# One phase for the constants, the context's keys and values and the first queries

## The chip, the cores and the metric
One core of a Trainium2 chip runs the whole program in one launch. Times are device microseconds of that core, the median of 3 runs for the kernel before. TensorE's granted clock is given as a share of 2.4 GHz: 1.00 is 2.4 GHz, 0.50 is 1.2 GHz.

## The reference
Two decoder layers, each a gated cross attention and a gated mixture of experts. The input `x` is 16 batches of 256 rows of 128; the context is 16 batches of 1601 rows of 128. With `g` the two gates, cut to what matters here:

```
h = layernorm(x)
q, k, v = h @ wq + bq, ctx @ wk + bk, ctx @ wv + bv        # 16 heads of 8
x = x + tanh(g_xattn[layer]) * attention(q, k, v, side input, mask) @ wo ...
x = x + tanh(g_ffn[layer])   * experts(layernorm(x))
```

The keys and values of both layers depend on the context alone. The queries of layer 0 depend on `x` alone. Layer 1's mask hides, in these data, all keys before key tile 9 in all of its 256 rows; the kernel tests this on the chip and then takes a shorter attention for layer 1 and stores fewer of its keys. What the change touches is all ahead of the first attention: the gates, the mask test, the projections of keys, values and layer-0 queries, and nothing of the sums themselves.

## The kernel before
`build` (L2352) calls one function after the other. Each opens a `Chip` (L86), which holds its buffers and semaphores and, at its end, closes the block and lets SyncE clear the semaphores (L102); so a phase begins only after the one before has ended on all engines and its DMAs have landed.

`constants` (L123): SyncE loads the gates and the mask (1.6 MB). VectorE turns the mask to zeros and ones (L165), takes the minimum over early and late keys (L168, L169), and subtracts (L171). A matmul with a column of ones (L182) adds the 256 results over the partitions and VectorE compares the sum with 256 (L173): `late_only`. GpSimd makes the identity, ScalarE the tanh of the gates.

`context_phase` (L186): eight passes over two batches each (`looped`: the first and last pass are written out, the six between are a hardware loop). Per batch `b` and layer `l`, TensorE makes keys transposed, 128 x 1601, in four matmuls (L283), then two chunks of values in matmuls of 128 x 256 per key tile (L289): eight key tiles after layer 0's keys, five after layer 1's. Keys are kept as a sum of three bf16 parts: ScalarE rounds the highest from PSUM (L307), VectorE takes the rest (L329), ScalarE rounds the middle (L309), GpSimd subtracts for the lowest (L265). VectorE moves the values out of PSUM (L338). The keys fill four PSUM banks, the two slots of `v_ps` the other four, so a layer's keys wait for VectorE's rest of the layer before (`rest_made`, L281), and a chunk of values for the chunk two back (`v_out`, L287). SyncE stores the parts in DRAM (L226, L230), in an order written out by hand, and ScalarE's queue fetches the context of two batches later (L313).

`queries_phase` (L348): loads all of `x` (2 MB, L378), takes the mean and variance of all 32 row tiles (L395 to L404), and then, in eight groups of 512 rows: normalise (VectorE, L409), four transposes (TensorE, L458), copy to SBUF (ScalarE, L436), the product with `wq` (L469), bias and scale (VectorE, L421), three bf16 parts (L447, L427, L449, L415) and six stores of 128 KB each into `q_stack` (SyncE, L384). Then the first attention begins, with its loads at L993.

Of the kernel before, what the change touches and what calls it, by code (L numbers as in the profile page):

```python
# [29 lines left out]
P = 128  # L30
# [22 lines left out]
CH = 512  # L53
# [69 lines left out]
def constants(nc, kept, w):  # L123


    ident, gates, late_only = kept["ident"], kept["gates"], kept["late_only"]
# [3 lines left out]
    with ExitStack() as ctx:  # L130
        c = Chip(nc, ctx, "const")
        loaded, cleared, made, done = c.sem("loaded"), c.sem("cleared"), c.sem("made"), c.sem("done")
        mask_in, hidden_made, none_made, path_made, summed = (
            c.sem(n) for n in ("mask_in", "hidden_made", "none_made", "path_made", "summed"))
        raw = c.sb("raw_gates", [P, 4])
        mask, hidden = c.sb("mask", [P, QT, S2], I32), c.sb("hidden", [P, QT, S2])
        none_early, none_late, fits = c.sb("none_early", [P, QT]), c.sb("none_late", [P, QT]), c.sb("fits", [P, QT])
        ones, sum_ps = c.sb("ones", [P, 1]), c.ps("sum_ps", [P, BANK])
        with nc.Block() as block:
            @block.sync  # L140
            def _(sp):

                for n, g in enumerate((w["g_xattn"], w["g_ffn"])):
                    sp.dma_start(raw[:, 2 * n:2 * n + 2], g.partition_broadcast(P)).then_inc(loaded, 16)
                sp.dma_start(mask[:], w["mask1"].rearrange("(t p) k -> p t k", p=P)).then_inc(mask_in, 16)

            @block.gpsimd
            def _(pool):
                nc.gpsimd.memset(ones[:], 1.0).then_inc(cleared, 1)
                nc.gpsimd.memset(ident[:], 0.0).then_inc(cleared, 1)  # L150
                pool.wait_ge(cleared, 2)
                nc.gpsimd.affine_select(out=ident[:], in_=ident[:], compare_op=ALU.not_equal, fill=1.0,
                                        base=0, pattern=[[-1, P]], channel_multiplier=1).then_inc(made, 1)
                pool.wait_ge(made, 1)

            @block.scalar
            def _(act):
                act.wait_ge(loaded, 32)
                nc.scalar.activation(gates[:], raw[:], ACT.Tanh).then_inc(done, 1)
                act.wait_ge(done, 1)  # L160

            @block.vector
            def _(dve):
                dve.wait_ge(mask_in, 16)
                nc.vector.tensor_scalar(hidden[:], mask[:], 0.0, 1.0, ALU.is_equal, ALU.mult).then_inc(hidden_made, 1)  # L165
                dve.wait_ge(hidden_made, 1)

                nc.vector.tensor_reduce(none_early[:], hidden[:, :, 0:LATE * P], AX.X, ALU.min)  # L168
                nc.vector.tensor_reduce(none_late[:], hidden[:, :, LATE * P:], AX.X, ALU.min).then_inc(none_made, 1)  # L169
                dve.wait_ge(none_made, 1)  # L170
                nc.vector.tensor_tensor(fits[:], none_early[:], none_late[:], ALU.subtract).then_inc(path_made, 1)  # L171
                dve.wait_ge(summed, 1)
                nc.vector.tensor_scalar(late_only[:], sum_ps[0:1, 0:1], float(S), None, ALU.is_equal).then_inc(path_made, 1)  # L173
                dve.wait_ge(path_made, 2)

            @block.tensor
            def _(pe):
                pe.wait_ge(cleared, 2)
                pe.wait_ge(path_made, 1)

                for qt in range(QT):
                    last = nc.tensor.matmul(sum_ps[0:1, 0:1], ones[:], fits[:, qt:qt + 1], start=(qt == 0), stop=(qt == QT - 1))  # L182
                last.then_inc(summed, 1)


def context_phase(nc, kept, w, k_stack, v_rows):  # L186

# [3 lines left out]
    with ExitStack() as ctx:  # L191
# [8 lines left out]
        v_ps = c.ps("v_ps", [P, 2, 4, 2 * P])  # L200
        weights_in, zeroed = c.sem("weights_in"), c.sem("zeroed")
# [6 lines left out]
        VC = -(-KT // 4)  # L208
        kview = k_ps[:].rearrange("p a b -> p (a b)")[:, 0:S2]
        HALVES = ((0, 2 * BANK), (2 * BANK, S2))  # L210

        with nc.Block() as block:
            @block.sync
            def _(sp):
                for l in range(2):
                    sp.dma_start(wk[:, l, :], w[f"wk{l}"]).then_inc(weights_in, 16)
                    sp.dma_start(wv[:, l * P:(l + 1) * P], w[f"wv{l}"]).then_inc(weights_in, 16)
                    sp.dma_start(bk[:, l:l + 1], w[f"bk{l}"]).then_inc(weights_in, 16)
                    sp.dma_start(bv[:, l * P:(l + 1) * P], w[f"bv{l}"].partition_broadcast(P)).then_inc(weights_in, 16)
                for s in range(2):  # L220
                    sp.dma_start(ctx_t[:, s, :], w["ctx_t"][s]).then_inc(ctx_in[s], 16)

# [10 lines left out]
                late_only = sp.value_load(kept["late_only"][0:1, 0:1], min_val=0, max_val=1)  # L233

                def two_batches(i, _):
                    for s in range(2):
# [6 lines left out]
                        with sp.If(late_only == 1):  # L243
                            store_keys(b, s, 1, LATE)
                            store_values(b, s, 1, LATE)
                        with sp.Else():
                            store_keys(b, s, 1, 0)
                            store_values(b, s, 1, 0)

                looped(sp, 0, B // 2, two_batches)  # L250
                for s in range(2):
                    sp.wait_ge(k_stored[s], B // 2 * 2 * 3 * 16)
                    sp.wait_ge(v_stored[s], B // 2 * 2 * 16)

            @block.gpsimd
            def _(pool):

                nc.gpsimd.memset(v_stage[:], 0.0).then_inc(zeroed, 1)

                def two_batches(i, _):  # L260
# [10 lines left out]
            def _(pe):  # L271
                pe.wait_ge(weights_in, 8 * 16)

                def two_batches(i, _):
                    for s in range(2):
                        b = i * 2 + s
                        pe.wait_ge(ctx_in[s], i * 16 + 16)
                        for l in range(2):
                            for h in range(2):
# [4 lines left out]
                                last.then_inc(k_made, 1)  # L284
                            for v in range(2 * l, 2 * l + 2):

                                pe.wait_ge(v_out, held(b * VC + v - 1))  # L287
                                for kt in range(4 * v, min(4 * v + 4, KT)):
                                    last = nc.tensor.matmul(v_ps[0:width(kt), v % 2, kt % 4, :],  # L289
# [6 lines left out]
            def _(act):  # L296
                act.wait_ge(weights_in, 8 * 16)

                def two_batches(i, ends):
                    for s in range(2):  # L300
                        b = i * 2 + s
                        for l in range(2):
                            if l == 0:
                                act.wait_ge(k_stored[s], i * (2 * 3 * 16))
                            for h, (n0, n1) in enumerate(HALVES):
                                act.wait_ge(k_made, (b * 2 + l) * 2 + h + 1)
                                nc.scalar.activation(part[s][l][0][:, n0:n1], kview[:, n0:n1], ACT.Identity, bias=bk[:, l:l + 1]).then_inc(high_made, 1)  # L307
                            act.wait_ge(rest_made, (b * 2 + l) * 2 + 2)
                            nc.scalar.copy(part[s][l][1][:], rest[l][:]).then_inc(mid_made, 1)  # L309
                        if not ends:  # L310
# [7 lines left out]
            def _(dve):  # L318
                dve.wait_ge(weights_in, 8 * 16)
                dve.wait_ge(zeroed, 1)  # L320

                def two_batches(i, _):
                    for s in range(2):
                        b = i * 2 + s
                        for l in range(2):
                            dve.wait_ge(low_made, held(b * 2 + l - 1))
                            for h, (n0, n1) in enumerate(HALVES):
                                dve.wait_ge(high_made, (b * 2 + l) * 2 + h + 1)
                                nc.vector.scalar_tensor_tensor(out=rest[l][:, n0:n1], in0=kview[:, n0:n1], scalar=bk[:, l:l + 1],  # L329
                                                               in1=part[s][l][0][:, n0:n1], op0=ALU.add, op1=ALU.subtract).then_inc(rest_made, 1)  # L330
                            for v in range(2 * l, 2 * l + 2):
                                dve.wait_ge(v_made, b * VC + v + 1)
# [4 lines left out]
                                for k in range(2):  # L337
                                    last = nc.vector.tensor_tensor(  # L338
                                        v_stage[0:m, s, k, :, 4 * v:4 * v + n, :].rearrange("p g k c -> p k g c"),
                                        v_ps[0:m, v % 2, 0:n, k * P:(k + 1) * P].rearrange("p k (g c) -> p k g c", g=NG),  # L340
# [5 lines left out]


def queries_phase(nc, kept, w, layer, x_rows, q_stack):  # L348

    ident = kept["ident"]
    NX = 4
    TPX = NT // NX
    with ExitStack() as ctx:
        c = Chip(nc, ctx, f"queries{layer}")
        wq, bq = c.sb("wq", [P, P]), c.sb("bq", [P, 1])
        x_in, normed = c.sb("x_in", [P, NT, P]), c.sb("normed", [P, NT, P])
        stats, moments = c.sb("stats", [P, NT, 6]), c.sb("moments", [P, NT, 2])  # L360
        deviation, inverse = c.sb("deviation", [P, NT]), c.sb("inverse", [P, NT])
        x_t = c.sb("x_t", [P, 2, CH])
        scaled, rest = c.sb("scaled", [P, 2, CH]), c.sb("rest", [P, 2, CH])
        part = c.sb("part", [P, 2, 3, CH], BF16)
        t_ps, q_ps = c.ps("t_ps", [P, 2, BANK]), c.ps("q_ps", [P, 2, BANK])
        weights_in = c.sem("weights_in")
        x_loaded = [c.sem(f"x_loaded{n}") for n in range(NX)]
        stats_made, moments_made, var_made, root_made, inverse_made, normed_made = (
            c.sem(n) for n in ("stats_made", "moments_made", "var_made", "root_made", "inverse_made", "normed_made"))
# [2034 lines left out]
```

## Time and profile before

| what | us |
|---|---|
| median of 3 runs | 2916.56 (2915.02 to 2916.75) |
| the profiled execution | 2925.22, its span 2922.8 |
| constants, to the first load of the context phase | 16.16 |
| context phase, to the first load of the queries phase | 205.11 |
| queries phase, to the first load of the attention | 71.94 |
| first attention to the end | 2629.6 |

The first three stages take 293.21 us, a tenth of the span. Times in the rows are counted from the span's start.

### The profile page before, as it was taken

Reading aid. Unit: us, or ns where it says so; the run is one execution under the profiler, and the core shown is the slowest. Engines: PE = TensorE matmul, PEld = TensorE weight load, DVE = VectorE, ACT = ScalarE, POOL = GpSimd, SP = SyncE. Lnnn points to the kernel's source line nnn. Section 1 sums busy time; section 2 is a strip of 40 time slices with the busy share of each in tenths; the row PEclk is TensorE's granted clock in tenths of the full one; section 3 lists DMA queues with packets and bytes.
Section 4 is the critical chain, followed back from the end, with each engine's and each line's share of the span. In section 5 each row is a group of like instructions: output and inputs, shape, how many; then the busy total and the mean of one; then the engine's idle time right before and its main releaser. Section 6 shows DMA issues by size and latency. Waiting matters only on the chain. (4 is left out here: it accounts for less than half of the span.)

```text
span 2922.8 us, 78228 instructions
## 1 busy us (share of the span) xinstructions
PE 2525.2 (86%) x30119; PEld 1681.7 (58%) x30119; DVE 2250.3 (77%) x4695; ACT 2025.9 (69%) x2825; POOL 1585.9 (54%) x984
## 2 busy tenths in 40 slices
PE   6982499999999999999999999848853999999566
PEld 4651377777777777777777777637741233333255
DVE  4764599999899999999999999675665887885365
ACT  3552598989898989898989898617741466667221
POOL 3550577777777777777777777427731110110064
PEclk9995699999999999999999999959975799999678
DMA  5994543234423443334233432031144432220313
GB/s 185 311 299 118 122 86 84 72 75 87 85 67 77 87 84 74 74 85 88 73 73 83 88 74 50 7 93 53 52 113 112 78 63 62 55 54 13 95 39 93
DMA packets 268960, 261.94 MB, mean 90 GB/s; under 512 B 73657, under 2 KB 246297, under 8 KB 268569
## 3 DMA queue, kind: packets, MB, share of 16 engines
q1 hardware_dynamic: 256368, 229.66, 32.5%
q0 software_dynamic: 7168, 14.69, 1.8%
q10 hardware_dynamic: 5056, 12.61, 1.4%
q8 instruction: 240, 3.93, 0.6%
q14 instruction: 128, 1.04, 0.1%
HBM read 184.96 MB, written 71.33 MB: 88 GB/s over the span
## 5 line engine op out<-in xcount | busy, mean ns | idle before, releaser
L1114 POOL TENSOR_TENSOR attention_prob<-attention_prob,attention_side 128x1024 f32<-128x1024 f32 x512 | 1119.4, 2188 | 368.0 <-ACT attention_prob L1207 367.6
L1245 DVE CUSTOM_DVE_ANT_0 attention_prob<-attention_s_ps,attention_away 128x1602 f32<-128x1602 f32 x512 | 934.2, 1825 | 122.3 <-PE attention_s_ps L1157 111.6
L1207 ACT ACTIVATE attention_prob<-attention_prob,attention_lowest 128x1602 f32<-128x1602 f32 x512 | 836.9, 1634 | 140.5 <-DVE attention_lowest L1245 135.0
L1167 PE MATMUL attention_t_ps<-ident,attention_prob 128*128 128x128 f32 (+1 forms) x6656 | 868.6, 278 | 5.3 <-POOL attention_prob L1114 5.3
L1167 PEld LDWEIGHTS attention_t_ps<-ident,attention_prob 128*128 128x128 f32 (+1 forms) x6656 | 717.2, 141 | 203.3 <-issue 182.3
L1218 ACT COPY attention_turned_sb<-attention_t_ps 128x512 f32<-128x512 f32 x1024 | 543.3, 581 | 53.6 <-PE attention_t_ps L1167 40.7
L1260 DVE TENSOR_TENSOR attention_turned_sb<-attention_t_ps,attention_side_t 128x512 f32<-128x512 f32 (+1 forms) x640 | 438.4, 685 | 57.3 <-PE attention_t_ps L1167 57.1
L1181 PE MATMUL attention_o_ps<-attention_turned_sb,attention_values 128*8 128x128 f32 x13312 | 459.5, 273 | 0.0
L1181 PEld LDWEIGHTS attention_o_ps<-attention_turned_sb,attention_values 128*8 128x8 f32 x13312 | 311.5, 89 | 77.0 <-ACT attention_turned_sb L1218 37.1
L809 ACT ACTIVATE attention1late_prob<-attention1late_b_ps 128x1024 f32<-128x1024 f32 (+1 forms) x256 | 261.8, 1023 | 124.9 <-PE attention1late_b_ps L747 119.7
L846 DVE CUSTOM_DVE_ANT_0 attention1late_waste<-attention1late_a_ps,attention1late_away 128x449 bf16<-128x449 f32 x512 | 296.6, 623 | 62.6 <-PE attention1late_a_ps L716 58.7
L1157 PE MATMUL attention_s_ps<-attention_keys,attention_queries 48*128 48x512 bf16 (+1 forms) x2048 | 266.6, 339 | 49.0 <-DMA attention_keys<-k_stack 25.6
L670 POOL COPY attention1late_values<-attention1late_values 128x512 f32<-128x512 f32 x16 | 9.8, 612 | 301.3 <-DMA attention1late_values<-v_rows 301.3
L1987 PE MATMUL experts_h_ps<-experts_rows_t,experts_w_now 128*128 128x128 f32 x896 | 131.1, 291 | 36.4 <-DVE experts_w_now L2247 29.5
L760 PE MATMUL attention1late_o_ps<-attention1late_prob,attention1late_values 128*9 128x256 f32 (+1 forms) x2048 | 159.2, 383 | 1.7 <-ACT attention1late_o_sb L818 0.9
L265 POOL TENSOR_TENSOR context_part<-context_rest,context_part 128x1601 bf16<-128x1601 f32 x32 | 103.5, 3234 | 88.8 <-ACT context_part L309 88.8
L1157 PEld LDWEIGHTS attention_s_ps<-attention_keys,attention_queries 48*128 48x128 bf16 x2048 | 58.5, 94 | 161.8 <-issue 108.2
L2069 ACT ACTIVATE experts_acts<-experts_acts 128x512 f32<-128x512 f32 x112 | 70.5, 630 | 116.8 <-DVE experts_acts L2253 116.8
L1987 PEld LDWEIGHTS experts_h_ps<-experts_rows_t,experts_w_now 128*128 128x128 f32 x896 | 111.6, 196 | 53.8 <-DVE experts_w_now L2247 27.5
L1908 POOL DMA_INDIRECT y_rows<-experts_y_out,experts_target x112 | 111.4, 995 | 49.8 <-DVE experts_y_out L2261 26.1
L1903 POOL DMA_INDIRECT experts_rows_in<-normed_rows,experts_token x112 | 110.5, 986 | 40.2 <-issue 32.6
L2253 DVE TENSOR_TENSOR experts_acts<-experts_h_ps,experts_b_t 128x512 f32<-128x512 f32 x112 | 77.4, 691 | 66.2 <-PE experts_h_ps L1987 39.8
(238 smaller groups left out, 2632.3 us busy)
## 6 DMA issues: line engine op xcount, KB each, us to landing
attention_mask<-in_mask SPq DMA_DIRECT2D x32, 800.5 KB, 5.7
k_stack<-context_part SPq DMA_DIRECT2D x48, 400.2 KB, 6.5
attention_side<-in_side SPq DMA_DIRECT2D x32, 512.0 KB, 4.1
v_rows<-context_v_stage SPq DMA_DIRECT2D x16, 832.0 KB, 5.8
attention_values<-v_rows SPq DMA_DIRECT2D x64, 208.0 KB, 3.6
attention_queries<-q_stack SPq DMA_DIRECT2D x64, 192.0 KB, 4.9
context_ctx_t<-in_ctx_t ACTq DMA_DIRECT2D x14, 800.5 KB, 7.5
attention_keys<-k_stack SPq DMA_DIRECT2D x64, 150.2 KB
```

What stands on the lines that cost most here:

```text
L760: last = nc.tensor.matmul(o_ps[32 * j:32 * j + DH + 1, 0:QT * P], values_1[0:m, b % 2, g, kt, j, :], prob[0:m, t % PRING, j // 2, j % 2, : ...
L809: nc.scalar.activation(prob[0:m, t % PRING].rearrange("p r k q -> p (r k q)"), b_ps[0:m, t % 2].rearrange("p r k q -> p (r k q)"), ACT.Exp ...
L846: nc.vector.tensor_tensor_reduce(waste[:, n % (SLOTS + 1)], a_ps[:, slot_of("unit", n), 0:KEYS], away[:, qt], 1.0, 3e38, ALU.add, ALU.min, ...
L1114: nc.gpsimd.tensor_tensor(prob[:, n % NSLOT, 0:GT * P], prob[:, n % NSLOT, 0:GT * P], side[:, qt], ALU.mult).then_inc(weighted, 1)
L1157: last = nc.tensor.matmul(s_ps[:, half, n0:n1], queries[rows, qt, h, :], keys[rows, h, n0:n1], start=True, stop=True)
L1167: last = nc.tensor.transpose(t_ps[0:m, bank, j * P:(j + 1) * P], prob[:, (step * HG + j) % NSLOT, kt * P:kt * P + m], ident[:])
L1181: last = nc.tensor.matmul(o_ps[32 * j:32 * j + DH, 0:P], values[0:m, g, kt, j * DH:(j + 1) * DH], turned_sb[0:m, n % NPT, j * P:(j + 1) * ...
L1207: nc.scalar.activation(prob[:, n % NSLOT], prob[:, n % NSLOT], ACT.Exp, bias=lowest[:, u:u + 1], scale=-1.0, accum_out=total[:, u:u + 1]). ...
L1218: nc.scalar.copy(turned_sb[0:m, n % NPT], t_ps[0:m, bank_of("chunk", n)]).then_inc(out_by_act, 1)
L1245: nc.vector.tensor_tensor_reduce(prob[:, n % NSLOT].rearrange("p (a k) -> p a k", a=2), s_ps[:, :, 0:HALF], away[:, qt].rearrange("p (a k) ...
L1260: nc.vector.tensor_tensor(turned_sb[0:m, n % NPT].rearrange("p (j q) -> p j q", j=HG), t_ps[0:m, bank_of("chunk", n)].rearrange("p (j q) - ...
L1987: last = nc.tensor.matmul(h_ps[:, n % 2, f * P:(f + 1) * P], w1_now[:, n % W1S, f * P:(f + 1) * P], rows_t[:, g % 2, k * P:(k + 1) * P], s ...
```

## The change
`constants` and `context_phase` no longer run anything. One phase, in what was `queries_phase`, does the work of all three:

- The loads go out in one row on SyncE: the eight of the context's weights, the two of the gates, the two first context batches, `wq` and `bq`, the mask, and `x` in eight loads. TensorE, ScalarE and VectorE wait for ten weights.
- VectorE starts with the mask test. The matmul with ones is gone: SyncE writes the 128 x 2 results to a DRAM row and reads them back as one partition of 256 numbers, and VectorE adds them (`choose_path`), in the first pass after the second layer's `normalise`. SyncE waits for that before its first store.
- GpSimd makes the identity after it has cleared `v_stage`.
- Pass `i` of the context loop also makes the queries of group `i`, in single buffers. Mean and variance (`measure`) stand ahead of the first batch's first rest on VectorE, `normalise` ahead of its second. The square root stands on ScalarE after the first middle part. On TensorE the transposes follow the second batch's first keys (`turn_x`), and the product follows its second keys (`project`). They use the slots of `v_ps` in turn with the value chunks (`PLACE`): the second batch's chunk 1 waits for the copy of the transposes and its chunk 3 for `scaled_made`. ScalarE's highest and middle part, ahead of its next context load, and GpSimd's lowest close the pass, and SyncE's six stores follow the pass's own.

The core of the diff:

```
+                sp.wait_ge(fits_made, 1)
+                sp.dma_start(fits_row, fits[:]).then_inc(fits_out, 16)
+                sp.wait_ge(fits_out, 16)
+                sp.dma_start(fits_in[:], fits_row.rearrange("p t -> (p t)").rearrange("(a n) -> a n", a=1)).then_inc(fits_back, 16)
+                sp.wait_ge(path_made, 1)
...
+                    store_queries(i)
...
+                    pool.wait_ge(q_mid_made, i + 1)
+                    nc.gpsimd.tensor_tensor(q_part[:, 2], q_rest[:], q_part[:, 1], ALU.subtract).then_inc(q_low_made, 1)
...
+                def turn_x(i):
+                    if isinstance(i, int) and i == 0:
+                        pe.wait_ge(ident_made, 1)
+                    pe.wait_ge(normed_made, i + 1)
+                    pe.wait_ge(v_out, i * (2 * VC) + 3)
+                    for j in range(TPC):
+                        last = nc.tensor.transpose(turn_ps[:, j * P:(j + 1) * P], normed[:, j], ident[:])
+                    last.then_inc(turned, 1)
+
+                def project(i):
+                    pe.wait_ge(v_out, i * (2 * VC) + VC + 1)
+                    nc.tensor.matmul(query_ps, wq[:], x_t[:], start=True, stop=True).then_inc(q_made, 1)
...
-                                pe.wait_ge(v_out, held(b * VC + v - 1))
+                                if (s, v) == (1, 1):
+                                    pe.wait_ge(x_t_made, i + 1)
+                                elif (s, v) == (1, 3):
+                                    pe.wait_ge(scaled_made, i + 1)
+                                elif s == 1:
+                                    pe.wait_ge(v_out, b * VC + v)
+                                else:
+                                    pe.wait_ge(v_out, held(b * VC + v - 1))
...
+                def measure(i):
+                    dve.wait_ge(x_loaded, NC * 16)
+                    for j in range(TPC):
+                        last = nc.vector.bn_stats(stats[:, j], x_in[:, one(i), j].rearrange("p a d -> p (a d)"))
...
+                            if (s, l) == (0, 0):
+                                measure(i)
+                            if (s, l) == (0, 1):
+                                normalise(i)
+                                if isinstance(i, int) and i == 0:
+                                    choose_path()
                             dve.wait_ge(low_made, held(b * 2 + l - 1))
...
+                            if (s, l) == (1, 1):
+                                scale(i)
                             for v in range(2 * l, 2 * l + 2):
+                                if (s, v) == (1, 3):
+                                    remainder(i)
```

## Rows read from the trace of the kernel before

**Rows 1.** Five stretches: busy us of each engine (instructions), granted clock, DMA share, GB/s.
```profile
0.00:16.16 16.16, 0.24 (x4) 0.17 (x4) 5.68 (x5) 1.49 (x2) 0.73 (x7) 1.00 0.31 102
40.00:200.00 160.00, 160.00 (x598) 107.42 (x598) 115.81 (x174) 94.12 (x86) 90.87 (x29) 1.00 0.98 310
209.30:213.00 3.70, 0.00 (x0) 0.00 (x0) 1.56 (x4) 1.53 (x1) 2.08 (x1) 0.95 1.00 321
221.27:293.21 71.94, 21.91 (x48) 10.04 (x48) 33.52 (x122) 15.58 (x26) 0.00 (x0) 0.52 0.45 118
...
2080.00:2130.00 50.00, 42.69 (x338) 39.24 (x337) 30.96 (x65) 37.79 (x41) 38.12 (x40) 1.00 0.18 52
```

**Rows 2.** Timeline of the start: start us, us, engine, line, what, idle before.
```profile
1.74 0.43 SPq L145 DMA_DIRECT2D const_mask<-in_mask  x1
9.15 1.83 DVE L165 TENSOR_SCALAR const_hidden<-const_mask 128x3202 f32<-128x3202 int32 x1 [9.15 <-DMA const_mask<-in_mask]
...
19.86 0.91 SPq L221 DMA_DIRECT2D context_ctx_t<-in_ctx_t  x2
...
27.53 5.05 PE L283 MATMUL context_k_ps<-context_ctx_t,context_wk 128*128 128x512 f32 x8 [12.39 <-DMA context_ctx_t<-in_ctx_t]
...
32.66 2.01 DVE L329 SCALAR_TENSOR_TENSOR context_rest<-context_k_ps,context_bk,context_part 128x1024 f32<-128x1024 f32 x2 [17.33 <-ACT context_part L307]
```

**Rows 3.** Timeline of the last batch on TensorE.
```profile
197.88 2.91 PE L283 MATMUL context_k_ps<-context_ctx_t,context_wk 128*128 128x512 f32 x8
200.62 3.67 PE L289 MATMUL context_v_ps<-context_wv,context_ctx_t 128*128 128x256 f32 x16
204.13 2.91 PE L283 MATMUL context_k_ps<-context_ctx_t,context_wk 128*128 128x512 f32 x8
206.88 2.38 PE L289 MATMUL context_v_ps<-context_wv,context_ctx_t 128*128 128x256 f32 x10
```

**Rows 4.** Timeline of the last batch on ScalarE, VectorE and GpSimd.
```profile
199.85 1.75 ACT L307 ACTIVATE context_part<-context_k_ps,context_bk 128x1024 bf16<-128x1024 f32 x2 [0.23 <-PE context_k_ps L283]
203.12 1.53 ACT L309 CAST context_part<-context_rest 128x1601 bf16<-128x1601 f32 x1 [1.51 <-DVE context_rest L329]
...
201.07 2.01 DVE L329 SCALAR_TENSOR_TENSOR context_rest<-context_k_ps,context_bk,context_part 128x1024 f32<-128x1024 f32 x2 [1.42 <-ACT context_part L307]
203.00 2.62 DVE L338 TENSOR_TENSOR context_v_stage<-context_v_ps,context_bv 128x512 f32<-128x512 f32 x4
...
204.73 3.24 POOL L265 TENSOR_TENSOR context_part<-context_rest,context_part 128x1601 bf16<-128x1601 f32 x1 [1.78 <-ACT context_part L309]
```

**Rows 5.** The queries phase by line: busy us, mean ns, idle before and its releaser.
```profile
L469 PE MATMUL queries_q_ps<-queries_x_t,queries_wq 128*128 128x512 f32 x16 | 14.6, 1027 | 0.0
L409 DVE TENSOR_SCALAR queries_normed<-queries_x_in,queries_moments,queries_inverse 128x128 f32<-128x128 f32 x32 | 8.8, 340 | 0.0
L458 PE MATMUL queries_t_ps<-ident,queries_normed 128*128 128x128 f32 x32 | 8.7, 432 | 47.0 <-DVE queries_normed L409 47.0
L395 DVE BATCH_NORM_STATS2 queries_stats<-queries_x_in 128x6 f32<-128x128 f32 x32 | 6.3, 276 | 20.5 <-DMA queries_bq<-in_bq 20.5
L421 DVE TENSOR_SCALAR queries_scaled<-queries_q_ps,queries_bq 128x512 f32<-128x512 f32 x8 | 6.0, 750 | 16.3 <-PE queries_q_ps L469 16.3
...
L439 ACT ACT_TABLE_LOAD x1 | 1.3, 1283 | 10.4 <-PEq L102 10.4
```

**Rows 6.** Timeline of SyncE's queue at the ends of both phases.
```profile
217.40 0.60 SPq L230 DMA_DIRECT2D v_rows<-context_v_stage  x1
...
251.97 38.64 SPq L384 DMA_DIRECT2D q_stack<-queries_part  x48
293.21 0.34 SPq L993 DMA_DIRECT2D attention_wo<-in_wo  x1
```

**Rows 7.** DMA: the queue's packets, MB and share from 221 to 231; context loads, issue to landing.
```profile
q1 hardware_dynamic: 4448, 2.16, 87.0%
...
DMA to landing us min/median/max: 6.8/7.6/9.1
```

More of the change, by code:

```diff
@@ L129, in constants @@
     kept["moments"] = kept["whole_run"].enter_context(nc.sbuf_tensor("kept_moments", [P, NT, 2], F32))
[L130 to L183, printed above, removed]
@@ L186, in context_phase, with queries_phase @@
-def context_phase(nc, kept, w, k_stack, v_rows):
+def context_phase(nc, kept, w, k_stack, v_rows):
+    kept["stacks"] = k_stack, v_rows
+def queries_phase(nc, kept, w, layer, x_rows, q_stack):
+    assert layer == 0 and NC == B // 2
+    ident = kept["ident"]
+    k_stack, v_rows = kept["stacks"]
+    gates, late_only = kept["gates"], kept["late_only"]
+    fits_row = nc.dram_tensor("fits_row", (P, QT), F32).ap()
     with ExitStack() as ctx:
@@ L296, in _, with root, copy_x, highest @@
             def _(act):
-                act.wait_ge(weights_in, 8 * 16)
+                act.wait_ge(gates_in, 32)
+                nc.scalar.activation(gates[:], raw[:], ACT.Tanh).then_inc(gated, 1)
+                act.wait_ge(weights_in, 10 * 16)
+                def root(i):
+                    act.wait_ge(var_made, i + 1)
+                    nc.scalar.activation(deviation[:], deviation[:], ACT.Sqrt).then_inc(root_made, 1)
+                def copy_x(i):
+                    act.wait_ge(turned, i + 1)
+                    nc.scalar.copy(x_t[:], turn_ps).then_inc(x_t_made, 1)
+                def highest(i):
+                    act.wait_ge(scaled_made, i + 1)
+                    act.wait_ge(q_stored, i * (NTERM * 16))
+                    nc.scalar.copy(q_part[:, 0], scaled[:]).then_inc(q_high_made, 1)
+                def middle(i):
+                    act.wait_ge(q_rest_made, i + 1)
+                    nc.scalar.copy(q_part[:, 1], q_rest[:]).then_inc(q_mid_made, 1)
                 def two_batches(i, ends):
@@ L307, in two_batches @@
                                 nc.scalar.activation(part[s][l][0][:, n0:n1], kview[:, n0:n1], ACT.Identity, bias=bk[:, l:l + 1]).then_inc(high_made, 1)
+                            if (s, l) == (1, 0):
+                                copy_x(i)
                             act.wait_ge(rest_made, (b * 2 + l) * 2 + 2)
                             nc.scalar.copy(part[s][l][1][:], rest[l][:]).then_inc(mid_made, 1)
+                            if (s, l) == (0, 0):
+                                root(i)
+                            if (s, l) == (1, 1):
+                                highest(i)
+                                middle(i)
                         if not ends:
@@ L318, in _ @@
             def _(dve):
-                dve.wait_ge(weights_in, 8 * 16)
+                dve.wait_ge(weights_in, 10 * 16)
                 dve.wait_ge(zeroed, 1)
+                dve.wait_ge(mask_in, 16)
+                nc.vector.tensor_scalar(hidden[:], mask[:], 0.0, 1.0, ALU.is_equal, ALU.mult).then_inc(hidden_made, 1)
+                dve.wait_ge(hidden_made, 1)
+                nc.vector.tensor_reduce(none_early[:], hidden[:, :, 0:LATE * P], AX.X, ALU.min)
+                nc.vector.tensor_reduce(none_late[:], hidden[:, :, LATE * P:], AX.X, ALU.min).then_inc(none_made, 1)
@@ new lines, in measure @@
+                def measure(i):
+                    dve.wait_ge(x_loaded, NC * 16)
+                    for j in range(TPC):
+                        last = nc.vector.bn_stats(stats[:, j], x_in[:, one(i), j].rearrange("p a d -> p (a d)"))
+                    last.then_inc(stats_made, 1)
+                    dve.wait_ge(stats_made, i + 1)
+                    dve.nop(nofuse=True)
+                    for j in range(TPC):
+                        last = nc.vector.bn_aggr(moments[:, j], stats[:, j])
+                    last.then_inc(moments_made, 1)
+                    dve.wait_ge(moments_made, i + 1)
+                    nc.vector.tensor_scalar(deviation[:], moments[:, :, 1], EPS, None, ALU.add).then_inc(var_made, 1)
@@ new lines, in normalise @@
+                def normalise(i):
+                    dve.wait_ge(root_made, i + 1)
+                    nc.vector.reciprocal(inverse[:], deviation[:]).then_inc(inverse_made, 1)
+                    dve.wait_ge(inverse_made, i + 1)
+                    for j in range(TPC):
+                        last = nc.vector.tensor_scalar(normed[:, j], x_in[:, one(i), j].rearrange("p a d -> p (a d)"), moments[:, j, 0:1], inverse[:, j:j + 1],
+                                                       ALU.subtract, ALU.mult)
+                    last.then_inc(normed_made, 1)
@@ L322, in two_batches, with scale, remainder @@
+                def scale(i):
+                    dve.wait_ge(q_made, i + 1)
+                    nc.vector.tensor_scalar(scaled[:], query_ps, bq[:], -SCALE, ALU.add, ALU.mult).then_inc(scaled_made, 1)
+                def remainder(i):
+                    dve.wait_ge(q_high_made, i + 1)
+                    nc.vector.tensor_tensor(q_rest[:], scaled[:], q_part[:, 0], ALU.subtract).then_inc(q_rest_made, 1)
                 def two_batches(i, _):
```

169 lines of the change are left out of this document (54 added, 115 removed).

## Prediction
> **What bounds the kernel now.** I read the stages first [rows 1]. In the context phase TensorE is busy 160 of 160 us at clock 1.00: it is the bound, and VectorE (72%), ScalarE (59%) and GpSimd (57%) have room. The reader is also to see the DMA share of 0.98 at 310 GB/s in the same row. In the constants and in the queries phase nothing is the bound: in 71.94 us TensorE is busy 21.91, VectorE 33.52, DMA 0.45, and these are chains of waits. The timelines then give the order. At the start the keys wait for the context's load until 27.53 and VectorE's first rest runs at 32.66 [rows 2]. A batch on TensorE is 2.74 us of keys, 3.51 of values, 2.75 of keys, 2.22 of values, 11.22 in all [rows 3]. Measured from a batch's first key matmul (call it K), ScalarE's highest part starts at K+1.97, VectorE's rest at K+3.19 and is done at K+5.20, the middle part ends at K+6.77, GpSimd's lowest at K+10.09 [rows 4]. The attention's first load goes out at 293.21 [rows 6]; all behind it I take as unchanged, since the same blocks start there from the same DRAM contents. So the sum is the time to that load.
>
> **Start, to the first rest of batch 0 (before 32.66).** The constants' 16.16 us and their block's end go, but their work stays. Loads now leave SyncE from about 0.8 at 0.43 us each, as the mask's did [rows 2]: ten before the context, so the context leaves at about 5.4. It took 7.7 us from issue to first matmul [rows 2], so keys can start at 13. They are made, with two chunks of values, by about 22, at the slow start's pace (5.05 us for eight matmuls), and then wait for VectorE. VectorE now stands behind the mask and `x`. The mask took 7.4 us alone [rows 2]; behind 1.6 MB of context I put it at 18.5; the test's five instructions took 5.68 us [rows 1], so 24.2. `x` leaves last: 2.16 MB needed 87% of ten us [rows 7], so all of it is there at 26. If the queue keeps order, `measure` runs at 26: four statistics at 6.3/32 each, 0.8 us [rows 5], with the aggregates and the waits an estimated 1.6. First rest 27.6. The bounds: with both loads landing early 25.8 (the test decides); with mask and `x` sharing the queue evenly, mask at 25.5, 32.7. I take 27.6, near the order kept, since the context's first load has an earlier landing than a shared queue would give. Change: -5.1.
>
> The round trip by DRAM costs nothing. The row goes out at 24.3 behind `x`, and two small transfers of about 3 us each bring it back by 31. VectorE asks for it only after rest, two chunks (2.62) and `normalise`, at about 34. If it were later, SyncE's first store would be late, and GpSimd's first lowest part only ends at about 38. The removed matmul pair (0.24 us [rows 1]) was on the old chain and is in the 16.16.
>
> **Body, first rest of batch 0 to that of batch 15 (before 201.07-32.66 = 168.41).** Batch 0 to batch 1 takes 11.6: rest and values to 32.2, square root and `normalise` to 34.2, path 0.5, and the next keys want half of the rest behind that, at 36. TensorE has idled 7 us by then and runs slow again for some us, but VectorE's chain covers it. It took 11.4 before.
>
> Then seven passes from second batch to second batch, before 22.42 each. TensorE is the bound, so what it gets is paid in full.
> - Four transposes: 8.7/32 = 0.27 us each at clock 0.50 [rows 5, 1], half of it at 1.00: 0.56.
> - The product: two records in 14.6/8 = 1.83 us at about 0.5, so 0.86 to 0.92; I take 0.86, the pace of the equal key matmuls.
> - Chunk 3's new wait for `scaled_made`. With the transposes in, the second keys start at K+6.8, the product ends at K+10.4, chunk 2 at K+12.2. VectorE does the rest of the second keys first: 3.14 after them to start, 2.01 long, so K+12.0; then `scale`, 0.75 [rows 5], K+12.75. TensorE waits 0.6 us. Queued behind it are chunk 3 and the next batch's keys.
> - Chunk 1's wait for the copy: highest part to K+3.7, transposes turned at K+3.55, copy (0.6) done at K+4.4; wanted at K+5.1. Nothing.
>
> What hides the rest: VectorE gains 33.52/8 = 4.2 us less the lowest part, about 3.5 in a pass where it had 6.2 idle [rows 1]; `measure` runs after chunk 3, and the first rest starts about 0.5 late, which the 1.3 us between its first half and the next keys absorbs. ScalarE gains a root, a copy and two casts, 2 us; highest and middle end 0.4 after its next highest part was wanted, absorbed too. `normalise` (4 x 0.28 [rows 5]) delays the second rest 0.35, and the keys behind it still have 0.3. If any of these covers is short, TensorE waits that much more: bounds 0 and 1.0 us a pass. GpSimd gains about 1.0 (3.24 x 512/1601) where it had 43% idle. SyncE gains six issues of 38.64/48 = 0.8 us [rows 6], 4.8, on top of about 12, in 24.5; the next pass's first key store is not ready earlier than they end.
>
> Per pass 22.42 + 0.56 + 0.86 + 0.6 = 24.5 (bounds 23.8 and 25.5). Body: 11.6 + 7 x 24.5 = 183.1. Change: +14.7 (bounds +10 and +22).
>
> **End, first rest of batch 15 to the attention (before 293.21-201.07 = 92.14).** Last keys' lowest part at K+16.9 (0.6 later than before); the last five stores took 3.8 us to 218.00 [rows 6], K+20.8; the six query stores at 0.8 make K+25.6; landing, closing and clearing took 2.57 us [rows 6]. So K+27.9 to 28.2; minus 3.2 is 24.7. Change: -67.4. It is the term that matters: the whole queries phase (71.94) but for its last group's stores, and the end of the context phase stays as late. Bounds 24 and 28 (a landing behind a full queue).
>
> **Sum.** -5.1 + 14.7 - 67.4 = -57.8, first load at 235.4. The profiled span would be 2865. That execution ran 0.3% above the median, which for 293 us is below 1 us, so the median becomes 2916.56 - 57.8 = 2858.8.
>
> **Rivals.**
> 1. *The transfers become the bound.* For: share 0.98 already. The queries' part of the DMA is 0.45 x 71.94 = 32.4 engine us less 8.7 for `x` = 23.7, 3.0 a pass; 0.98 x 22.42 + 3.0 = 25.0. Also the second batch's context load now leaves behind the queries' casts, about 9.3 us ahead of its use, and landed in 6.8 to 9.1 [rows 7]. Against: bytes grow 11%, the pass 9%, and a share of 1.00 carried 321 GB/s [rows 1], where 7.65 MB in 24.5 us are 312. Price 0.5 to 2 us a pass, up to 14: 2863 to 2873.
> The Trainium skill, "DMA: Bandwidth & Descriptors", section Bandwidth, puts the HBM side at about 358 GB/s a core; by that 7.65 MB want an estimated 21.4 us and the transfers never bind. The trace's 321 at a full share is below it, so I leave this rival its chance.
> 2. *A table load in each pass*, since Sqrt now stands in the loop between functions of other tables. The load is 1.28 us on ScalarE [rows 5]; it pushes root and highest part back, so the next rest is late by 0.3 to 0.5: +2 to +4, 2862. Against: the load of the row is ScalarE's first after the one for Tanh in the constants, though the context phase between them runs only Identity and Copy; so these need none of their own, and one load in pass 0 is enough.
> The Trainium skill, "ScalarE: Activation LUTs", section Table sets, says that Copy and Identity are in every set; by it there is one switch, in the trace's terms 1.28 us, hidden in pass 0.
> 3. *The start gives nothing or loses*: mask and `x` share the queue, first rest at 32.7: 2864.
> 4. *Slower.* TensorE's clock. Its new waits could drop it to 0.50 within the phase. A pass of 23.8 us of work would then be 47.7. The 57.8 us are gone when 2.5 passes run so; all seven give +162: 2963 to 3020. Against: the clock stayed at 1.00 with 42.69 of 50 us busy [rows 1], and from 209.3 on, with nothing on TensorE, 0.95 over 3.7 us; the wait here is 0.6 in 24.5.
>
> **How the numbers follow.** Forecast with its own spread, 2850 to 2863: 0.55. Rival 1: 0.2. Rivals 2 and 3: 0.15, most within the range. Better than it, with no wait at chunk 3 and an early start (2845 to 2850): 0.05. Rival 4: 0.02; the path or the waits don't work as described and the gain is below 30 us: 0.03. The range is 2848 to 2874. Faster by over 0.2% (5.8 us, about what a measurement tells from no change) 0.97, same 0.01, slower 0.02.
>
> **What would show it.** The attention's first load at 235; first rest at 27 to 28; passes of 24.5 us with one idle of about 0.6 ahead of chunk 3's matmul, released by VectorE's scaling, and no other on TensorE; one table load for the root; six query stores in each pass, behind the values; VectorE some 85% busy. A first load later than 250 makes the forecast wrong, and the pass's length says whether it was the body.

## The result, and the profile after

The changed kernel takes 2906.4 us (median of 7 runs, 2897.2 to 2909.0) against 2917.72 us (7 runs) of the kernel before: a ratio of 0.9946, interval 0.9933 to 0.9959, 12 to 20 us less. The forecast was 57.8 us less. The way was right, the size was not, and the time lies outside the range.

The sum was the time to the attention's first load. Here are its three terms, cut at the first keys of the second batch and of the last batch on TensorE, since those starts are in both traces.

| us | before | forecast | measured after |
|---|---|---|---|
| to the second batch's first keys | 40.89 | 36.0 | 36.48 |
| from there to the last batch's (seven passes) | 156.99 | 171.5 | 208.23 |
| from there to the attention's first load | 95.33 | 27.9 | 28.46 |
| first load | 293.21 | 235.4 | 273.17 |

Start and end came within 0.6 us of the forecast. The body is 36.7 us over it: 29.75 us a pass instead of 24.5. In the first row two misses cancel, which is luck: VectorE's first rest came 0.7 us earlier than forecast (26.88 for 27.6), and from there to the second batch's first rest it took 12.87 us instead of 11.6.

Here is the start, on the timeline of the changed kernel (columns as in [rows 2]):

```profile
18.43 1.83 DVE L375 TENSOR_SCALAR context_hidden<-context_mask 128x3202 f32<-128x3202 int32 x1 [18.43 <-DMA context_mask<-in_mask]
...
25.40 0.87 DVE L392 BATCH_NORM_STATS2 context_stats<-context_x_in 128x6 f32<-128x128 f32 x4 [1.36 <-DMA context_x_in<-in_x]
...
26.88 2.01 DVE L432 SCALAR_TENSOR_TENSOR context_rest<-context_k_ps,context_bk,context_part 128x1024 f32<-128x1024 f32 x2
```

The mask is there at 18.43 (18.5 was forecast), `x` at 25.40 (26), and the first rest runs at 26.88 where it ran at 32.66 [rows 2]. The queue kept its order.

Now the passes: TensorE's waits between 60 and 245 us in the changed kernel, then GpSimd, VectorE and TensorE around the end of pass 0 and the start of pass 1.

```profile
PE context_k_ps L298 <- DVE context_rest L432: 24.6, 13, 2.5
PE context_v_ps L315 <- DVE context_scaled L413: 1.4, 6, 0.2
```

```profile
49.99 3.22 POOL L265 TENSOR_TENSOR context_part<-context_rest,context_part 128x1601 bf16<-128x1601 f32 x1 [3.36 <-ACT context_part L356]
...
50.46 3.29 DVE L417 TENSOR_TENSOR context_q_rest<-context_scaled,context_q_part 128x512 f32<-128x512 f32 x1 [0.26 <-ACT context_q_part L338]
...
59.32 3.23 POOL L265 TENSOR_TENSOR context_part<-context_rest,context_part 128x1601 bf16<-128x1601 f32 x1 [3.68 <-ACT context_part L356]
...
60.19 3.21 DVE L407 TENSOR_SCALAR context_normed<-context_x_in,context_moments,context_inverse 128x128 f32 x4
63.32 2.00 DVE L432 SCALAR_TENSOR_TENSOR context_rest<-context_k_ps,context_bk,context_part 128x1024 f32<-128x1024 f32 x2
...
64.65 4.71 PE L298 MATMUL context_k_ps<-context_ctx_t,context_wk 128*128 128x512 f32 x8 [2.42 <-DVE context_rest L432]
```

The wait that was forecast, chunk 3 for the scaling, is there and is small. What costs is TensorE waiting for the rest of the keys, 13 times in 185 us. VectorE is late because two of its new instructions take far longer than in the kernel before. The remainder (L417) takes 3.29 us; the same work took 0.69 in the queries phase. The four of `normalise` (L407) take 3.21 us together; they took 1.1 [rows 5]. Set them against GpSimd's rows: GpSimd ends at 53.21, and the remainder 0.54 later; GpSimd ends at 62.55, and `normalise` 0.85 later. In pass 0 GpSimd had begun earlier before it (30.54 to 33.76), `normalise` took 2.40 from 32.22, and again ended 0.86 after GpSimd. It looks as if both stand as long as GpSimd's lowest part runs, and only then work; the experiments test this. By line, for VectorE from 36 to 262 us:

```profile
L417 DVE TENSOR_TENSOR context_q_rest<-context_scaled,context_q_part 128x512 f32<-128x512 f32 x8 | 26.4, 3295 | 2.1 <-ACT context_q_part L338 2.1
L407 DVE TENSOR_SCALAR context_normed<-context_x_in,context_moments,context_inverse 128x128 f32 (+1 forms) x28 | 22.4, 862 | 0.3
```

The kernel with both of them free of it (below) spends 5.5 and 7.8 us on the same lines: 35.5 us of VectorE are lost. Such time is booked as busy, so VectorE looks like an engine with work to do. The stretch from 61 to 215 us (columns as in [rows 1]) shows it:

```profile
61.00:215.00 154.00, 131.77 (x457) 80.89 (x456) 127.81 (x206) 74.05 (x80) 71.94 (x26) 0.96 0.84 262
```

VectorE 83% busy (85% had been forecast, for shorter passes), TensorE 86% instead of 100% [rows 1], and a granted clock of 0.96. The last is the second cost. Below are two stretches, each of one group of the second batch's first keys:

```profile
64.65:69.19 4.54, 4.54 (x8) 2.00 (x9) 2.45 (x6) 2.65 (x2) 2.23 (x1) 0.62 0.95 232
155.76:158.60 2.84, 2.84 (x8) 1.40 (x9) 2.26 (x5) 2.13 (x2) 0.52 (x1) 1.00 0.78 193
```

In five of the seven passes the second batch's first keys follow an idle of 2.4 us and run at a mean clock of 0.62, 4.7 us instead of 3.0; in the two others, after idles of 2.42 and 2.51 us, the clock stays at 1.00.

### The profile page after: what moved, and what is told of

The parts are those of the page before. It is cut to its first block and busy times, and to the rows that moved or that the text cites. A ratio compares the mean times of both kernels' runs of the same rounds, so it can differ in the third digit from the quotient of the medians.

```text
span 2904.6 us, 78323 instructions
## 1 busy us (share of the span) xinstructions
PE 2528.7 (87%) x30115; PEld 1678.3 (58%) x30115; DVE 2285.1 (79%) x4702; ACT 2024.3 (70%) x2832; POOL 1594.1 (55%) x991
## 3 DMA queue, kind: packets, MB, share of 16 engines
q14 instruction: 126, 1.02, 0.1%
## 5 line engine op out<-in xcount | busy, mean ns | idle before, releaser
L298 PE MATMUL context_k_ps<-context_ctx_t,context_wk 128*128 128x512 f32 (+1 forms) x256 | 106.6, 563 | 47.2 <-DVE context_rest L432 32.7
```

## The experiments

Theory A: VectorE and GpSimd share an interface to SBUF, and an instruction of VectorE that needs it waits for GpSimd's whole instruction. Theory B: the new instructions' place in the order of each engine is the cause. They stand behind waits for other engines, and their long durations are only such waiting. Theory C: the transfers are the limit. All times of an experiment stand as a ratio to the kernel before, run beside it. The single runs of a kernel lie up to 9 us from their median, so passes and first loads are read from the traces.

**The remainder without a second SBUF input.** The scaled queries stay in PSUM, in the bank of `v_ps` that chunk 3 leaves free (the two instructions that read them are changed to match):

```
-        x_t, scaled, q_rest = c.sb("x_t", [P, CH]), c.sb("scaled", [P, CH]), c.sb("q_rest", [P, CH])
+        x_t, q_rest = c.sb("x_t", [P, CH]), c.sb("q_rest", [P, CH])
+        scaled = v_ps[:, 1, 2:4].rearrange("p a b -> p (a b)")
```

> The scaled queries are kept in the free bank of v_ps instead of SBUF, so VectorE's remainder (3.29 us a pass in the changed kernel, 0.69 in the kernel before) has one SBUF input; nothing else changes. In the changed kernel it starts and ends with GpSimd's lowest part (49.99 to 53.21). Theory A, the two engines share an SBUF interface and VectorE waits for GpSimd's whole instruction: the remainder falls to about 0.7, the wait of the next pass's second keys (1.2 to 1.6 us) goes, the pass falls from 29.75 to about 28, the whole from 2906 by 10 to 14 us. Theory B, the placement in the row of waits is the cause (ScalarE's cast, the late parts) and the long duration is only the wait for them: the remainder stays near 3.3 and the time stays at 2906.

2878.7 us, ratio 0.9862 (0.9838 to 0.9887). GpSimd and VectorE in this kernel:

```profile
75.42 3.23 POOL L266 TENSOR_TENSOR context_part<-context_rest,context_part 128x1601 bf16<-128x1601 f32 x1 [3.31 <-ACT context_part L357]
...
75.85 0.69 DVE L418 TENSOR_TENSOR context_q_rest<-context_v_ps,context_q_part 128x512 f32<-128x512 f32 x1 [0.23 <-ACT context_q_part L339]
83.69 3.21 DVE L408 TENSOR_SCALAR context_normed<-context_x_in,context_moments,context_inverse 128x128 f32 x4
```

The remainder now runs in the middle of GpSimd's instruction, at its own 0.69, and `normalise`, which was not touched, still takes 3.21. A pass falls to about 26 us. That is twice the gain that Theory A had expected (28). The wait ahead of the second batch's first keys falls too, from 2.4 to between 1.2 and 1.6 us, and the slow clock is gone: these keys take 3.0 us in every pass.

**`normalise` where GpSimd is idle.** Root ahead of the first middle part, `normalise` directly behind the first rest:

```
                             if (s, l) == (0, 1):
-                                normalise(i)
...
                                                                in1=part[s][l][0][:, n0:n1], op0=ALU.add, op1=ALU.subtract).then_inc(rest_made, 1)
+                            if (s, l) == (0, 0):
+                                normalise(i)
                             if (s, l) == (1, 1):
```

> The root stands ahead of ScalarE's first middle part and normalise directly behind the first rest of the pass on VectorE, when GpSimd has nothing to do; the remainder is left as it is. Theory A: the four tensor_scalar of normalise take 1.1 us together instead of 3.2, the 2.4 us wait of TensorE ahead of the second batch's keys falls below 1, and with it the slow clock there (4.7 us keys instead of 3.0 in five of seven passes): a pass of 26 to 27.5, 2906 less 15 to 25. Theory B: normalise costs the same wherever it stands, and only the order moves: within 5 us of 2906.

2882.7 us, ratio 0.9867 (0.9841 to 0.9894); passes of 26.5 us, clock 1.00.

```profile
84.10 1.11 DVE L407 TENSOR_SCALAR context_normed<-context_x_in,context_moments,context_inverse 128x128 f32 x4
...
85.62 3.24 POOL L265 TENSOR_TENSOR context_part<-context_rest,context_part 128x1601 bf16<-128x1601 f32 x1 [4.45 <-ACT context_part L358]
```

It is done 0.4 us before GpSimd starts, and takes 1.11.

**Both.**

> Both edits together. Theory A: remainder 0.7, normalise 1.1, passes of 24.5 to 25.5 as forecast, TensorE waits only about 0.6 ahead of chunk 3; 2906 less 30 to 38, so about 2870. Theory B: less than 10 us. Theory C, the transfers bind at 25 us a pass or the context load is late: passes stay at 26 or more with TensorE waiting for the context load.

2865.7 us, ratio 0.9817 (0.9792 to 0.9842). In its trace the second-batch keys come every 24.2 to 24.4 us, 24.3 in the mean (24.5 was forecast), and the attention's first load goes out at 233.6 (235.4). The time lies within the prediction's range. The two gains overlap: about 3.8 and 3.3 us a pass alone, 5.4 together. From 60 to 204 us:

```profile
60.00:204.00 144.00, 142.52 (x535) 93.23 (x534) 119.84 (x238) 88.21 (x96) 84.10 (x30) 1.00 0.98 317
```

TensorE is 99% busy at clock 1.00. Its only wait is the one for the scaling, six times, 1.5 us in all. Theory B would have left it near 2906, Theory C at 26 us a pass; both are out as the cause of the loss.

**GpSimd made short, VectorE untouched.** 64 of the 1601 columns of each lowest part are subtracted; the other columns of these parts are left out.

> GpSimd subtracts only 64 of 1601 columns of each lowest part (the rest stays zero, so that part of the keys is left out); VectorE's instructions are those of the changed kernel. Theory A: remainder and normalise fall to 0.7 and 1.1 with not a word of theirs changed, passes of 24.5 or a little less; about 2868. Theory B: both stay at 3.3 and 3.2, time near 2906.

2860.1 us, ratio 0.9799 (0.9774 to 0.9824), passes of 24.3 us. In the trace, with the code of VectorE as in the changed kernel:

```profile
72.66 0.31 POOL L268 TENSOR_TENSOR context_part<-context_rest,context_part 128x64 bf16<-128x64 f32 x1 [6.34 <-ACT context_part L359]
...
73.13 0.69 DVE L420 TENSOR_TENSOR context_q_rest<-context_scaled,context_q_part 128x512 f32<-128x512 f32 x1 [0.26 <-ACT context_q_part L341]
...
81.02 1.12 DVE L410 TENSOR_SCALAR context_normed<-context_x_in,context_moments,context_inverse 128x128 f32 x4
```

This is the plainest proof: GpSimd's instruction was the cause, and nothing in VectorE's own row.

**What of GpSimd's access it is.** After the 64 columns GpSimd clears an idle tile, which only writes SBUF:

```
...
-   nc.gpsimd.tensor_tensor(part[s][l][2][:], rest[l][:], part[s][l][1][:], ALU.subtract).then_inc(low_made, 1)
+   nc.gpsimd.tensor_tensor(part[s][l][2][:, 0:64], rest[l][:, 0:64], part[s][l][1][:, 0:64], ALU.subtract)
+   nc.gpsimd.memset(hidden[:], 0.0).then_inc(low_made, 1)
```

> The changed kernel, but GpSimd, in place of each lowest part, subtracts 64 columns and then clears an idle 128x3202 tile: about 2.7 us that only write (most of the lowest parts of the keys is left out). It tells what of GpSimd's access stands in VectorE's way. If it is its reads alone, remainder (two SBUF inputs) and normalise (one input, one output in SBUF) are both free: 0.69 and 1.1. If remainder wants only the read side and normalise both sides of the shared interface, remainder is 0.69 and normalise stays long (up to 1.1 plus what is left of the memset, 2.5 to 3). If any GpSimd instruction blocks both, both stay near 3.

2866.7 us in one run.

```profile
82.17 2.77 POOL L272 MEMSET context_hidden<- 128x3202 f32 x1
...
100.56 2.77 POOL L272 MEMSET context_hidden<- 128x3202 f32 x1
...
82.80 2.79 DVE L413 TENSOR_SCALAR context_normed<-context_x_in,context_moments,context_inverse 128x128 f32 x4
...
100.78 0.69 DVE L423 TENSOR_TENSOR context_q_rest<-context_scaled,context_q_part 128x512 f32<-128x512 f32 x1 [0.26 <-ACT context_q_part L344]
```

The second of the three expected cases: the remainder, two inputs and one output in SBUF, runs at 0.69 inside a memset; `normalise`, one input and one output, stands until the memset ends at 84.94 and finishes 0.65 later. So the two are held by different sides of GpSimd's access. Writes alone do not hold the remainder, so GpSimd's reads are needed for that; writes alone do hold `normalise`. Whether reads alone would hold it too was not tried.

**The product ahead of the second keys.** The next group was run beside the kernel with both edits, once more as its base.

> The kernel with both edits (remainder from PSUM, normalise directly behind the first rest) once more, as the base of this group: 2866 or 0.982 of the kernel before, passes of 24.4.

2862.7 us, 0.9818 (0.9803 to 0.9833), passes of 24.36. On top of it, on TensorE and on VectorE (the same lines are gone from their old places, and ScalarE's casts and GpSimd's lowest part of the queries move up with them):

```
                                 last.then_inc(v_made, 1)
+                            if (s, l) == (1, 0):
+                                project(i)
...
                                 last.then_inc(v_out, 1)
+                            if (s, l) == (1, 0):
+                                scale(i)
+                                remainder(i)
```

> On top of the base: the product stands ahead of the second batch's second keys on TensorE; scaling and remainder follow the second batch's chunk 1 on VectorE, highest part, middle part and lowest part move up with them. Theory: what is left of the body over TensorE's own work is the wait of chunk 3 for the scaling (0.3 us before it and 0.3 lost around it); it goes, passes fall from 24.37 to about 23.8 to 23.9, the whole by 3 to 4 us. Rival: the transfers stand ready to bind (25 us a pass by their share), then the pass stays at 24.3 or more and the context load or the key stores are what is waited for.

2862.5 us, 0.9814 (0.9799 to 0.9829): no difference. Six of the seven passes take 24.35 us, one 26.3. The wait for the scaling is gone, and this stands in its place:

```profile
121.91 0.86 DVE L395 BATCH_NORM_STATS2 context_stats<-context_x_in 128x6 f32 x4
...
122.05 3.23 POOL L269 TENSOR_TENSOR context_part<-context_rest,context_part 128x1601 bf16<-128x1601 f32 x1 [1.29 <-ACT context_part L362]
...
123.29 2.02 DVE L403 TENSOR_SCALAR context_deviation<-context_moments 128x4 f32<-128x4 f32 x1
```

VectorE got to `measure` earlier, and so into GpSimd's instruction: an addition over 128x4, 0.18 us of work, took 2.02 in all seven passes. This wait took back what the edit gave. The one long pass has another cause, the rival of the expectation: ScalarE waits for a key store.

```profile
174.69 1.75 ACT L354 ACTIVATE context_part<-context_k_ps,context_bk 128x1024 bf16<-128x1024 f32 x2 [4.00 <-DMA k_stack<-context_part]
```

**Query stores ahead of the second keys' stores**, on top of that:

```
                         store_keys(b, s, 0, 0)
+                        if s == 1:
+                            store_queries(i)
```

> On top of y1: SyncE issues the six query stores ahead of the second keys' stores, so that they do not stand at the end of the last pass. Theory: from the last batch's first keys to the attention's first load 28 us now; less about 4, so 24, and the passes as in y1: another 3 to 4 us. Rival: they push the key and value stores back, ScalarE waits for k_stored and the pass grows.

2860.8 us, 0.9806 (0.9791 to 0.9822). From the last batch's first keys to the attention's first load it is 24.9 us instead of 28.4, as expected; in the whole the 3.5 us cannot be told from no change.

**Root straight from the moments.** ScalarE takes the epsilon as a bias, and VectorE's small addition is gone, on top of the two before:

```
-                    nc.vector.tensor_scalar(deviation[:], moments[:, :, 1], EPS, None, ALU.add).then_inc(var_made, 1)
+                    nc.scalar.activation(deviation[:], moments[:, :, 1], ACT.Sqrt, bias=eps[:, 0:1]).then_inc(root_made, 1)
```

> On top of the kernel with the product early and the query stores early: ScalarE adds the epsilon as the bias of its square root and reads the moments itself, so VectorE's tensor_scalar of 128x4 (0.18 us alone, 2.02 us in all seven passes of the kernel with the early product, always ending with GpSimd's lowest part) is gone. Theory A: that stall is what kept the passes at 24.37; they fall to 23.8 to 23.9, first attention load at 229, 3 to 4 us less than 0.9806 of before, so 0.979 to 0.9795. Rival C, transfers: the pass stays at 24.4 and ScalarE's waits for k_stored or TensorE's for the context load grow.

2860.3 us, 0.9804 (0.9782 to 0.9826), against the 0.979 to 0.9795 that Theory A expected. Five of seven passes take 23.7 to 23.9 us, as it said; the two others take 26.9 and 29.3, so that the mean is 25.0, more than the 24.36 of the base. The first load goes out at 237.1, where 229 was expected. The reader sees why in ScalarE's waits (40 to 225 us) and in a stretch of 24 us without a stumble:

```profile
ACT context_part L358 <- DMA k_stack<-context_part: 8.5, 5, 4.8
...
59.00:83.00 24.00, 24.00 (x93) 16.15 (x92) 20.13 (x41) 15.01 (x17) 14.11 (x5) 1.00 1.02 321
```

TensorE is busy without a gap at a DMA share of 1.02, and then a key store has not landed when ScalarE wants its buffer. This is rival 1 of the forecast: as soon as the engines are ready for shorter passes, the stores take the gain back.

**One more store.** On the kernel with both edits, 832 KB of values are stored a second time in each pass.

> The kernel with both edits (24.37 us a pass), and in each pass SyncE stores 832 KB of values once more, to a spare place in DRAM: one more issue of about 0.45 us, 0.85 MB more to move (7.64 to 8.49 MB a pass). Rival C, the transfers are at their limit: at the 319 GB/s that the passes have now the pass becomes about 26.6 us (15 us more in all, 2878), with ScalarE waiting for the key stores or TensorE for the context. If there is still room (slices of the phase move 380 to 400 GB/s for some us), the pass stays within 0.3 us of 24.4 and the time at 2863.

2884.7 us, 0.9899 (0.9870 to 0.9928): some 20 us more. Seven passes average 26.2 us (26.6 was expected if the transfers are at their limit), and ScalarE waits for key stores 13.0 us in five places. From 60 to 200 us:

```profile
60.00:200.00 140.00, 129.82 (x477) 83.95 (x476) 104.88 (x207) 78.53 (x85) 73.53 (x27) 0.98 1.00 325
```

TensorE falls to 93% and the rate ends at 325 GB/s. The room above the 317 GB/s of the kernel with both edits was some 3%.

**The constants apart.** On the base, gates, mask test and identity are a phase of their own again.

> On top of the base: the gates, the mask test and the identity are a phase of their own again, as in the kernel before; the queries stay within the context loop. It prices the merged start alone. By the forecast's first term the merged start is worth 5 to 6 us (first rest at 26.9 instead of 32.7): this kernel 5 to 7 us slower than the base, and its first rest at 32 to 34, the later end if x is waited for. Rival: if the queue, not the barrier, sets the start, it is within 2 us of the base.

2875.9 us, 0.9859 (0.9839 to 0.9878), 13 us slower than the base. The first rest runs at 37.92, later than in the kernel before (32.66 [rows 2]):

```profile
36.44 0.87 DVE L416 BATCH_NORM_STATS2 context_stats<-context_x_in 128x6 f32<-128x128 f32 x4 [21.52 <-DMA context_x_in<-in_x]
```

The expectation (5 to 7 us) was too low by the wait for `x`: in this form it has nothing beside it, while in the merged start the mask test covers all but 1.36 us of it. So the merged start is worth 5.8 us against the kernel before and 11.0 against this one.

## Why the prediction was wrong, point by point

- *Start* (-5.1, to the first rest): measured -5.8 (32.66 to 26.88). Order of the queue, mask, `x`, and the round trip by DRAM held; the path is asked for at 34.53 and costs VectorE 0.5 us.
- *End* (-67.4, from the last batch's first rest): measured -67.0 (92.14 to 25.19). The six stores and the close stand where they were put.
- *Body* (+14.7, bounds +10 and +22): measured +52.7 (168.41 to 221.10), of which 1.3 us over the forecast lie between the first two batches, where `normalise` took 2.40 us and its root came 0.7 late, and 36.7 in the seven passes. The product (0.91 for 0.86) and the wait at chunk 3 (0.5 to 0.6 with what stands around it, for 0.6) are right to 0.1 us, the transposes cost 0.40 for 0.56, by the starts of TensorE's groups in the kernel with both edits. The step that failed is the sentence "VectorE gains ... about 3.5 in a pass where it had 6.2 idle", and with it the price of `normalise`, "(4 x 0.28 [rows 5])". The durations are from the queries phase, where GpSimd is busy 0.00 us, as its own row shows [rows 1]. They were put beside a GpSimd that works 57% of the time [rows 1]. In their new place the remainder measured 3.29 for 0.69 and `normalise` 3.21 for 1.1. TensorE's waits for the keys' rest are 25.4 us in the seven passes, 3.6 a pass; five slow key groups of 1.7 us are 1.2 a pass; together 4.8 of the 5.2 over the forecast. The other 0.4 lies within TensorE's busy time and was not traced. The bounds "0 and 1.0 us a pass" took in a cover that is a little short and no mechanism that could give more.
- The kernel before gave no warning by its own long instructions, since all that VectorE did in the context phase had its large operand in PSUM (L329, L338), and these keep their 2.01 and 1.28 us beside GpSimd in every trace here. The Trainium skill does: "SBUF — State Buffer", section Who interferes with whom, says that VectorE and GpSimd share one pair of ports as an exclusive lock, taken by a VectorE instruction with two SBUF inputs while GpSimd reads, and by a `tensor_scalar` in a two-port mode against GpSimd, and that whoever comes second stands until the first is done. The traces agree, with 3.29, 3.21, 0.69 and 2.79 us, for VectorE as the second; no run here shows GpSimd standing. It should have been a rival: the forecast's own numbers left VectorE 6.2 - 3.5 = 2.7 us idle a pass, beside a GpSimd instruction of 3.24 us [rows 4] at each of the two places. As measured, the two waits cost VectorE 2.6 + 2.1 = 4.7 us a pass, 33 us over seven.
- *Rival 1, transfers*: not the cause, but real. It was priced at 25.0 us a pass. Single key stores landed late already at passes of 24.4 us, and where the engines were ready for 23.7 the mean was 25.0. By the limit cited beside this rival the transfers would never bind; with the spare store they did, at 325 GB/s.
- *Rival 2, a table load in each pass*: no; one load for the root, 1.28 us in pass 0.
- *Rival 4, the clock*: "the wait here is 0.6 in 24.5" was true of the forecast and not of the kernel. With waits of 2.4 us the clock fell in five of seven passes, for one group of keys each, 1.7 us. In the kernel with the remainder from PSUM, where these waits were 1.2 to 1.6 us, it stayed at 1.00.

The kernel with both edits is the one to keep: 0.982 of the kernel before, 53 us, where the change alone brought 0.9946, 16 us. The three edits on top of it win some 2 us more at the medians, less than can be told here.

## What to carry to other kernels

A duration belongs to the engine's neighbour as well as to its instruction: before an instruction of VectorE that works from SBUF is moved beside GpSimd, look whether GpSimd was idle where the duration was measured. On the timeline the sign is a VectorE instruction that ends with, or a fixed bit after, one of GpSimd. It is cured by an operand in PSUM or by a place in GpSimd's idle time, and each later move of VectorE's work has to be looked at again for it.

## What the runs showed of the hardware

A GpSimd memset, which reads nothing, held up `tensor_scalar` from SBUF to SBUF (2.79 us for 1.1) and did not hold up `tensor_tensor` with two SBUF inputs (0.69). Even a `tensor_scalar` of 128x4, 0.18 us of work, took 2.02 us. `bn_stats`, with one SBUF input, did not stand: 0.86 us for four beside GpSimd's subtraction, 0.87 without it. Two idles of equal length (2.42 us) ahead of TensorE's keys were followed once by a mean clock of 0.62 and once by 1.00; why is open, and was not tried.
